# Expert results gated and added in DRAM, fp16 queue rows, and expert preparation moved into the second attention

### What does this kernel compute?

```python
x = x + _attention(_layer_norm(x, ln1_g, ln1_b), qkv_w, qkv_b, proj_w, proj_b)   # 12 heads of 16
xn = _layer_norm(x, ln2_g, ln2_b).reshape(B * N, C)
logits = xn @ gate_w                                   # 8 experts
top_logits, top_idx = jax.lax.top_k(logits, 2)
top_gates = jax.nn.softmax(top_logits, axis=-1)
h = jax.nn.gelu(jnp.einsum('td,edh->teh', xn, w1) + b1, approximate=False)       # 192 -> 768
y = jnp.einsum('teh,ehd->ted', h, w2) + b2                                       # 768 -> 192
return x + jnp.einsum('ted,te->td', y, gates)
```

### Which lines change?

Each tile's result gets its bias b2 and its gate on VectorE and is scattered with an adding DMA into `total`, a DRAM copy of h that the second attention writes as it goes; at the end `total` is copied to the output, and the combine stage is gone. Queue rows hold the fp16 high and low parts of z2, token number, first expert and both gates, so a tile is transposed in fp16. The gain of the second norm is folded into the weights and its offset, through w1, into b1. Five experts' raw weights are staged (two before), and the tile table, the padding of the queues, part of the weight splits and three of the folds are done in the second attention's tail. The table has 71 tiles. The orders of the steps of both stages are new.

```diff
-ROW = 2 * P + 2
+ROW = D + 4
...
         @block.sync
         def _(sp):
-            for e in range(2):
-                staged.load(sp, A, e)
+            mix.load_consts(nc, sp, A, route.tiles)
+            for e in range(mix.STAGES):
+                mix.load(sp, A, e)
+            sp.wait_ge(tokens_ready, 2)
...
+            with sp.Fori(0, n_seq) as t:
+                sp.wait_ge(h_ready, t + 1)
+                sp.dma_start(route.total[bass.ds(P * t, P), :], h_all[:, seq(t)]).then_inc(mix.total_set, 16)
+            table.pad_queues(sp, route, mix)
...
-            def copy_z2(t, u):
-                waits_apart(pool, (consts_ready, 3), (z2_ready, t + 1))
-                nc.gpsimd.tensor_copy(z2[u][:, D:2 * P], z2[u][:, P:D]).then_inc(z2_copy_ready, 1)
...
+            def z2_high(t, u):
+                act.wait_ge(z2_ready, t + 1)
+                wait(act, queued[u], 8 * (t - u))
+                wait(act, xm_filled, t - 3)
+                hi = rows[u][:, 0:D].bitcast(F16)
+                nc.scalar.copy(hi[:, 0:P], z2[u % 2][:, 0:P])
+                nc.scalar.copy(hi[:, 2 * P:2 * P + DB], z2[u % 2][:, P:D]).then_inc(z2_hi_ready, 1)
...
+            act.wait_ge(mix.total_set, 16 * (n_seq + TILE // P))
+            for e in range(mix.STAGES):
+                mix.split_high(nc, act, e)
...
+            def z2_low(t, u):
+                dve.wait_ge(z2_hi_ready, t + 1)
+                row = rows[u][:, 0:D].bitcast(F16)
+                nc.vector.tensor_tensor(row[:, P:2 * P], z2[u % 2][:, 0:P], row[:, 0:P], ALU.subtract)
+                nc.vector.tensor_tensor(row[:, 2 * P + DB:3 * P], z2[u % 2][:, P:D], row[:, 2 * P:2 * P + DB], ALU.subtract
+                                        ).then_inc(z2_lo_ready, 1)
...
+            dve.wait_ge(running_ready, n_seq)
+            table.make(nc, dve, route, mix, bank_st[0][:, 0, :], prob[0][:, 0, 0:2, :])
+            for e in range(mix.EARLY):
+                mix.split_low(nc, dve, e)
...
             def transpose_z2(t, u):
-                pe.wait_ge(z2_copy_ready, t + 1)
+                pe.wait_ge(z2_lo_ready, t + 1)
...
-                transpose_x(bank_w[1], z2[u]).then_inc(xm_filled, 1)
+                dst = bank_w[1].bitcast(F16)
+                for k in range(3):
+                    last = nc.tensor.transpose(dst[:, k * P:(k + 1) * P], rows[u][:, k * DB:(k + 1) * DB].bitcast(F16), ident16[:])
+                last.then_inc(xm_filled, 1)
...
+            pe.wait_ge(x1_ready, n_seq)
+            table.spread(nc, pe, bank_st[0][:, 0, :], prob[0][:, 0, 0:2, :], ident)
+            for e in range(mix.FOLDED):
+                mix.fold(nc, pe, bank_e, given.norm2, e)
...
-        self.tiles = 2 * self.tokens // TILE + N_EXP
+        self.tiles = 2 * self.tokens // TILE + N_EXP - 1
...
+    def split_low(self, nc, dve, e):
+        u, c, cc = e % self.STAGES, slice(e * HID, (e + 1) * HID), slice(e * HC, (e + 1) * HC)
+        dve.wait_ge(self.hi_ready, 3 * e + 3)
+        nc.vector.scalar_tensor_tensor(self.w1.a_lo[:, c], self.raw1[u][:, 0, :], self.gain[:, 0:1], self.w1.a_hi[:, c],
+                                       ALU.mult, ALU.subtract).then_inc(self.lo_ready, 1)
...
             def scatter(j, u):
-                waits_apart(pool, (zeroed, 2), (dest_step, 4 * j + 4), (y_stored[u], 16 * (j - u)),
-                            (y_stored[1 - u], 16 * (j + u)))
...
+                waits_apart(pool, (table_ready, 3), (dest_ready, j + 1), (y_ready, j + 1), (y_stored, 32 * j))
                 for a in range(A2):
                     nc.gpsimd.indirect_dma_start(
...
+                        out=route.total, out_offset=bass.IndirectOffsetOnAxis(ap=dest[u][:, a:a + 1].bitcast(U32), axis=0),
+                        in_=y_out[u % 2][:, a, :], in_offset=None, compute_op=ALU.add).then_inc(y_stored, 16)
...
+            def add_b2(j, u):
+                dve.wait_ge(chunk_used, HC * j + HC)
+                wait(dve, y_ready, j)
+                nc.vector.scalar_tensor_tensor(y_sum[:], bank_y[u % 2][:, 0:A2 * D].rearrange("p (a d) -> p a d", d=D), 1.0 / W_SCALE,
+                                               mix.b2[:, bass.ds(expert[u], 1), :].to_broadcast([P, A2, D]), ALU.mult, ALU.add
+                                               ).then_inc(y_sum_ready, 1)
+
+            def gate_y(j, u):
+                dve.wait_ge(y_sum_ready, j + 1)
+                dve.wait_ge(meta_ready, j + 1)
+                wait(dve, y_stored, 32 * (j - 1))
+                nc.vector.tensor_tensor(y_out[u % 2][:], y_sum[:], gate[u][:].unsqueeze(2).to_broadcast([P, A2, D]), ALU.mult
+                                        ).then_inc(y_ready, 1)
...
             def transpose_x(j, u):
...
-                    nc.tensor.transpose(bank_x[u][:, c], x_rows[u][:, a, 0:P], ident[:])
-                    last = nc.tensor.transpose(bank_x[u][:, d], x_rows[u][:, a, P:2 * P], ident[:])
+                    for k in range(3):
+                        last = nc.tensor.transpose(dst[:, k * TILE + a * P:k * TILE + (a + 1) * P],
+                                                   x_rows[u % 2][:, a, k * DB:(k + 1) * DB].bitcast(F16), ident16[:])
...
-                    if c == 0:
-                        mm(dst, ones_rows[:], bias2[:, bass.ds(e, 1), :].rearrange("p o d -> p (o d)"), a == 0, False,
-                           skip_group_check=True)
...
+            sp.wait_ge(y_stored, 32 * NT)
+            sp.dma_start(out_rows[0:HALF_OUT, :].rearrange("(p k) d -> p (k d)", p=P),
+                         route.total[0:HALF_OUT, :].rearrange("(p k) d -> p (k d)", p=P)).then_inc(out_stored, 16)
...
-def combine(nc, A, h_all, route, out, sb, sem, n_seq):
```

More of the change, by code:

```diff
@@ L134, in phases, with kept @@
     psum = [pairs[i // 2][:, i % 2, :] for i in range(8)]
[L135 to L145, removed]
+    with ExitStack() as later:
+        def kept(n, s, d):
+            return sb(n, s, d, later)
+        route = Route(nc, kept, n_seq)
+        given = SecondWeights(kept, sem, n_seq)
+        with ExitStack() as ctx, phase_semaphores(nc) as own:
+            first_attention(nc, A, h_all, ident, ident16, ones_rows, neg_low, half_pow, pairs, given, route,
+                            lambda n, s, d: sb(n, s, d, ctx), own, n_seq)
+        mix = Mixture(h_all, kept, sem)
+        table = TileTable(route.tiles, kept, sem)
+        with ExitStack() as ctx, phase_semaphores(nc) as own:
+            second_attention(nc, A, h_all, ident, ident16, ones_rows, half_pow, pairs, given, route, mix, table,
+                             lambda n, s, d: sb(n, s, d, ctx), own, n_seq)
         with ExitStack() as ctx:
-            experts(nc, A, h_all, ident, ones_rows, psum, route, staged, lambda n, s, d: sb(n, s, d, ctx), sem, n_seq)
-        with ExitStack() as ctx:
-            combine(nc, A, h_all, route, out, lambda n, s, d: sb(n, s, d, ctx), sem, n_seq)
+            experts(nc, A, ident, ident16, half_pow, given.norm2, psum, route, mix, table, out, lambda n, s, d: sb(n, s, d, ctx), sem)
 def first_attention(nc, A, h_all, ident, ident16, ones_rows, neg_low, half_pow, pairs, given, route, sb, sem, n_seq):
@@ L782, in load, with second_attention @@
         sp.dma_start(route.running[:], A["queue_start"].partition_broadcast(P)).then_inc(done, 16)
-    LOADS = 16 * (6 + 4 + 3 + 2 + 12 + 3)
-def second_attention(nc, A, h_all, ident, ident16, ones_rows, half_pow, pairs, given, route, staged, sb, sem, n_seq):
+    LOADS = 16 * (6 + 5 + 3 + 2 + 12 + 3)
+def second_attention(nc, A, h_all, ident, ident16, ones_rows, half_pow, pairs, given, route, mix, table, sb, sem, n_seq):
     HD = 16
@@ L1527, in experts, with __init__, load_consts, split_high @@
-def experts(nc, A, h_all, ident, ones_rows, psum, route, staged, sb, sem, n_seq):
+        self.tiles = 2 * self.tokens // TILE + N_EXP - 1
+        self.total = nc.dram_tensor("total", [self.tokens + TILE, D], F32, kind="Internal").ap()
+class Mixture:
+    STAGES = 5
+    EARLY = 2
+    FOLDED = 3
+    def __init__(self, h_all, sb, sem):
+        parts = N_EXP * HID // 2
+        self.w1 = Split.__new__(Split)
+        self.w1.a_hi, self.w1.a_lo, self.w1.b_hi, self.w1.b_lo = (
+            h_all[:, i * parts:(i + 1) * parts].bitcast(F16) for i in range(4))
+        self.w2_hi = sb("w2_hi", [P, N_EXP * HC, D], F16)
+        self.w2_lo = sb("w2_lo", [P, N_EXP * HC, D], F16)
+        self.raw1 = [sb(f"raw_w1_{u}", [P, 2, HID], F32) for u in range(self.STAGES)]
+        self.raw2 = [sb(f"raw_w2_{u}", [P, HC, D], F32) for u in range(self.STAGES)]
+        self.gain = sb("w1_gain", [P, 2], F32)
+        self.b1_raw = sb("b1_raw", [P, N_EXP * HC], F32)
+        self.b1 = sb("b1", [P, N_EXP * HC], F32)
+        self.b2 = sb("b2", [P, N_EXP, D], F32)
+        self.padding = sb("padding", [P, TILE // P, ROW], F32)
+        self.rest = sb("rest", [P, TILE // P], F32)
+        self.start = sb("queue_start", [P, N_EXP], F32)
+        self.tile_no = sb("tile_no", [P, 1], F32)
```

(198 more changed lines are left out.)

530 lines of the change are left out of this document (179 added, 351 removed).

### What does the profiler show before the change?

The page is one execution under the profiler, slowest core; times in us unless marked ns, Lnnn a source line. Parts: engine busy times, 40 slices in busy tenths (PEclk is TensorE's granted clock), DMA queues, the critical chain, the costliest instruction groups (busy, mean ns, idle before and its releaser), DMA issues. The chain is left out here.

```text
span 2103.4 us, 76412 instructions
## 1 busy us (share of the span) xinstructions
PE 1823.4 (87%) x24176; PEld 1612.5 (77%) x24177; DVE 1580.9 (75%) x4368; ACT 1352.2 (64%) x3632; POOL 1114.2 (53%) x2509
## 2 busy tenths in 40 slices
PE   3999999999999986999999999970789999999920
PEld 2899999999999974877777778760689988988920
DVE  5788888888888865888788888863777777777756
ACT  3777777777777764877777777851666655665610
POOL 4444544445444411677777777772355555555520
PEclk9999999999999997999999999975899999999965
DMA  4101101010110101000000000003522212222247
GB/s 109 31 24 26 26 24 28 22 28 24 26 28 23 28 11 44 20 30 30 28 28 30 28 28 30 30 31 83 167 74 62 62 61 64 65 63 61 66 151 228
DMA packets 71381, 106.48 MB, mean 51 GB/s; under 512 B 22939, under 2 KB 54409, under 8 KB 71311
## 3 DMA queue, kind: packets, MB, share of 16 engines
q0 software_dynamic: 28032, 68.99, 11.1%
q1 hardware_dynamic: 34063, 30.32, 5.3%
q10 hardware_dynamic: 9216, 6.30, 0.9%
HBM read 66.08 MB, written 39.48 MB: 50 GB/s over the span
## 5 line engine op out<-in xcount | busy, mean ns | idle before, releaser
L1724 ACT ACTIVATE hf<-banks,b 128x256 f32<-128x256 f32 x432 | 204.0, 474 | 174.8 <-PE banks L1860 123.8
L403 ACT ACTIVATE prob<-banks,low 128x128 f32<-128x128 f32 x768 | 220.9, 383 | 35.6 <-DVE low L538 35.6
L1860 PE MATMUL banks<-w_hi,h_hi 128*128 x864 | 213.1, 247 | 10.4 <-issue 5.3
L1860 PE MATMUL banks<-w_hi,h_lo 128*128 x864 | 212.6, 246 | 0.0
L1860 PE MATMUL banks<-w_lo,h_hi 128*128 x864 | 212.6, 246 | 0.0
L1097 ACT ACTIVATE u_prob<-banks,u_low 128x128 f32<-128x128 f32 x768 | 205.7, 405 | 6.0 <-DVE u_low L1238 5.8
L1832 DVE CAST h_hi<-hf 128x256 f16<-128x256 f32 x432 | 131.5, 304 | 99.3 <-PE banks L1860 87.6
L1667 POOL DMA_INDIRECT y_tokens<-y_out,dest_now x144 | 153.3, 1064 | 84.2 <-issue 74.1
L1836 DVE TENSOR_TENSOR h_lo<-hf,h_hi 128x256 f16<-128x256 f32 x432 | 182.7, 423 | 12.2 <-DVE h_hi L1832 1.3
L1026 POOL DMA_INDIRECT x_queue<-u_z,u_slot_now x128 | 134.8, 1053 | 71.9 <-issue 69.5
L624 PE MATMUL banks<-xt_hi,w_qk_a_hi 128*128 128x128 f16 x768 | 169.1, 220 | 4.1 <-DVE xt_c L526 4.1
(11 more groups left out here) (326 smaller groups left out, 7567.9 us busy)
## 6 DMA issues: line engine op xcount, KB each, us to landing
x_rows<-x_queue POOLq DMA_DIRECT2D x72, 258.0 KB
y_rows<-y_tokens SPq DMA_DIRECT2D x64, 192.0 KB, 3.1
out<-h_all ACTq DMA_DIRECT2D x64, 96.0 KB, 3.3
staged_w<-in_L_ffn_w SPq DMA_DIRECT2D x8, 576.0 KB, 6.8
staged_w<-in_L_ffn_w SPq DMA_DIRECT2D x8, 384.0 KB, 3.4
staged_w<-in_L_ffn_w SPq DMA_DIRECT2D x16, 192.0 KB, 5.1
y_tokens<-y_out,dest_now POOLq DMA_INDIRECT x144, 2.4
x_queue<-zeros SPq DMA_DIRECT2D x8, 258.0 KB, 2.6
```

The source lines that it names most:

```text
L403: last = nc.scalar.activation(prob[j][:, x, c, :], bank_st[j][:, x, c * P:(c + 1) * P], ACT.Exp, bias=low[j][:, x, c:c + 1], scale=-1.0)
L1724: nc.scalar.activation(hf[c % DEPTH][:], bank_h[c % DEPTH][:, 0:TILE], ACT.Gelu, bias=b1[:, bass.ds(expert[u] * HC + c, 1)], scale=1.0 / W ...
L1860: return nc.tensor.matmul(dst, lhsT, rhs, start=start, stop=stop, **k)
```

### What were the times without the change?

| | before |
|---|---|
| median of 3 runs | 2101.59 us (2101.35 to 2104.6) |
| profiled execution, its own time | 2105.02 us |
| its span | 2103.4 us |
| TensorE busy | 1823.4 us (87%) |
| VectorE busy | 1580.9 us (75%) |
| ScalarE busy | 1352.2 us (64%) |
| GpSimd busy | 1114.2 us (53%) |
| mean granted TensorE clock | 0.942 of full speed |

### Faster or slower?

The kernel now needs 2.3% less time.

The changed kernel takes 2055.07 us (median of 4 runs, 2052.42 to 2059.59) against 2102.89 us for the kernel before: a ratio of 0.9773, 95% interval 0.9755 to 0.9791. It is 48 us faster; 138 were forecast (1965 us; the terms of the sum make 136). Its span is 2052.4 us, 51.0 less than before, and falls into three parts, divided at the experts' first and last up matmul. (A tile's hidden width of 768 is worked in six chunks, 0 to 5: the up matmuls on TensorE, the gelu on ScalarE, a split into fp16 high and low parts, h_hi and h_lo, on VectorE, and the down matmuls on TensorE.)

What follows compares the result with a forecast made beforehand. TensorE was taken to set the pace of both changed stages, the second attention and the experts. Savings of 58 (end), 40 (experts), 30 (transition) and 8 (second attention) sum to 136, so 1965 us, 1915 to 2025 in 8 of 10 cases.

Steps and rivals of the forecast that it cites:

- the experts' term: Experts' tiles: fewer, cheaper transposes and no bias matmuls save TensorE 0.7 us a tile, 50 us, counted as 40.
- the other two parts: Start to first up matmul and last up matmul to the end: forecast to save 38 and 58 us.
- The strongest way to the other side: Experts' tiles: adding scatters wait for one another, 9 us a tile, 125 us more, 2105 us in all; slower given 0.03.
- The end: After the last matmul: a 6.3 MB DRAM copy replaces fetches, adds and stores, about 35 us against 94, 58 saved.
- The second attention: Second attention: fp32 transposes of z2 go, two operations a sequence come on ScalarE and VectorE; about 8 us saved, mostly uncertain.
- the transition: From 1433 to 1476 us, before the experts: early constants, simpler table, five experts staged; about 30 of 43 us go.

### Why the prediction failed, and where it held

**The step that failed** is the experts' term: "0.7 us of a tile, over 71 tiles, with one tile less, 50 us if nothing else binds", counted as 40 us saved. It took for granted that TensorE, which set the pace before, would go on setting it in the new order of steps. It did not: a tile took 8.11 us instead of 7.13, and the stretch from first to last up matmul became 57 us longer instead of 40 shorter. That difference of 97 us is more than the whole error; the other two parts saved 108 us where 96 were forecast.

**The size of that term was wrong as well.** It put a tile's four fp32 transposes at 0.85 us by their spacing. They are 0.21 us apart at the start of the stage, where the granted clock was 0.50; in the steady part (clock 1.00) the four take 0.44 us before the next matmul starts:

```profile
1701.24 0.27 PE L1870 MATMUL banks<-ident,x_rows 128*128 128x128 f32 x1
...
1701.68 0.27 PE L1860 MATMUL banks<-c_x_hi,w_a_hi 128*128 128x256 f16 x1
```

The six fp16 transposes took 0.34 us, three quarters of that where a third was estimated, and the two bias matmuls of a tile 0.17, so TensorE lost 0.27 us of work a tile and not 0.7. (And 0.7 us over 71 tiles is 50 us already, without the tile less.) With the old order of steps the stretch from first to last up matmul took 488.9 us, 43 less than before. That is near the 40 forecast, but by luck: by these figures 7 us are the tile less, 19 TensorE's smaller work, and the other 17 or so gaps that TensorE had before, 7.13 us a tile for about 6.86 us of work.

**The main cause of the measured outcome:** about 108 us were saved ahead of and behind the experts' tiles, and 57 of them were given back in the tiles because the new order of steps makes TensorE wait for VectorE. A tile's hidden width is worked in six chunks, each an up matmul, a gelu on ScalarE, a split into fp16 parts on VectorE and a down matmul. VectorE's list put the add of b2, the multiplication by the gate, and then a register load and the three gate operations between the last down matmul of a tile and the splits of chunks 2 and 3 of the next, which TensorE needs. VectorE was busy for only 72% of the time, but it works its list in order, so what stands ahead of an urgent step delays it: in the round of the chain of waits from 1707.86 us on, 3.6 us of some 8 ran through those steps and the two splits. The Trainium skill's page "TensorE: Matmul & The Clock Gate" (section "Architectural detail: the array is 16× 32×32, not 1× 128×128") says of ScalarE's and VectorE's queues that they are strictly first in, first out; the trace and the runs below agree.

**Shown, not only argued.** With the same work in the old order of steps on TensorE, ScalarE and VectorE the changed kernel took 1956.45 us and 6.63 us a tile, and its chain of waits from 1500 to 1900 us was TensorE's to 99.7%. With only VectorE's two passes over a tile moved behind the split of the next chunk it took 2033.13 us (7.74 us a tile); with the gate operations moved off the front of chunk 3 too, 2004.56 us (7.24). Without the gating it took 1969.6 us (6.78). So VectorE's new steps hardly cost anything where its list has room for them, and 0.87 us a tile by their two places alone where it has not. The remaining 0.61 us a tile come with the rest of the order (TensorE's and ScalarE's lists, the rest of VectorE's, the lags); what exactly in it costs them was not tried, and stays open.

**The strongest way to the other side** was named as the adding scatters, each waiting for the last. Its sum does not come out, either: 9 us a tile is some 2.4 us more than the 6.6 that the forecast counts on (7.17 less 40 us over 71 tiles), 170 us over 71 tiles and not 125. It was the wrong rival: made plain writes, the scatters issued in 0.97 us instead of 1.55 and landed in 2.4 us instead of 3.6, and the kernel took 2049.39 us at 8.06 us a tile, hardly a change. The stretch did lose to a serial loop, but to one through the engines' lists. With the old order the scatter is close behind: its last rounds follow one another in 6.2 us, against TensorE's 6.6 us a tile, and from about 1905 us to the end the chain of waits runs through them.

**The end** held: 62 us saved against 58 forecast. The fetches, the 128 additions and the stores gave way to a copy of 6.3 MB at 283 GB/s, where 243 GB/s had been assumed.

**The second attention and the transition** held in sum, 46 us against 38, but not in their parts. The attention's sequences came every 8.70 us instead of 9.19 (the spacing of the reductions of the scores, over some 480 us), about 31 us over 64, and its last scores came 35 us earlier (at 1362.7 us instead of 1397.7), where 8 had been given; whether the fp16 transposes or the new order did it was not parted. From there to the first up matmul it took 67.7 us instead of 78.8: 11 us saved where 30 were forecast. The transition took in something the forecast left out: the folds of the norm's offset through w1, 96 fp32 matmuls that leave 192 records, 0.26 us apart for six of the eight experts, while TensorE's granted clock was 0.50. With five sixths of them left out the kernel took 2031.98 us, 23 us less, and the first up matmul came 12 us earlier.

### What carries over to other kernels?

When work leaves the busiest engine, the pace is set by the longest loop through all engines' lists, so a forecast has to walk that loop in the new order, step by step: here 1.5 us a tile hung on the order of three lists, 0.9 of it on where 1.6 us of VectorE's work stood, with no engine full. A new step belongs in a list at a place where its engine would otherwise wait, not ahead of a step that the busiest engine is waiting for; the chain of waits of a steady stretch shows which that is. Small preparations moved into a transition still cost time if the engine that runs them is the one that the next stage is waiting for: here 23 us of some 37. And a spacing is to be read in the stretch that the forecast is about, at its clock: the same transposes were 0.21 us apart at one and 0.11 us at the other.

### What did the runs show of the hardware?

- An indirect scatter of 128 rows of 768 bytes that adds in DRAM took 1.55 us to issue and 3.6 us to land (medians); the same scatter as a plain write took 0.97 and 2.4 us.
- A fp32 matmul that gives a single column left two records in the trace, 0.26 us apart at a granted clock of 0.50, 6.2 us for the 12 matmuls of an expert (mostly 0.16 us where it stood at 0.81 and 0.88 in the mean). The weight loads fill this time: from 1400 to 1410 us they are busy for 9.71 of the 10 us, at a median of 282 ns for 64 rows and 288 ns for 128. The Trainium skill's page "TensorE: Matmul & The Clock Gate" (section "LDWEIGHTS (loading the stationary operand)") says that the load goes by columns and not by rows, and the trace agrees.
- Four fp32 transposes of 128x128 took 0.44 us of TensorE at a granted clock of 1.00, six fp16 ones of the same shape 0.34 us.
- A copy from DRAM to DRAM on two queues, in rows of 24.6 KB, moved 6.3 MB in the last 22.4 us, 283 GB/s.
